# Slot lists of a top-2 expert layer put in tile order by a TensorE product, with GpSimd's tile loop written out

**Trace summary.** How to read it: one execution, slowest core, us unless ns; L and a number is a source line. 1 busy time by engine, 2 the same in 40 slices (tenths; PEclk the granted TensorE clock), 3 DMA queues, 4 the chain that set the end, 5 groups by cost and what they waited for, 6 DMA issues and landing times.

```text
span 463.9 us, 8460 instructions
## 1 busy us (share of the span) xinstructions
PE 339.0 (73%) x2178; PEld 212.4 (46%) x2179; DVE 276.5 (60%) x765; ACT 212.3 (46%) x352; POOL 295.8 (64%) x420
## 2 busy tenths in 40 slices
PE   0548677766676678363476999999999999999940
PEld 0435645654465546233363555544544544454420
DVE  3695999999999996867681443433333343334310
ACT  2765768665867598347700232323222222322220
POOL 1584356956695659938755377767666766676641
PEclk9957779777988588667667999999999999999995
DMA  8646612950293036423504256665666556656651
GB/s 260 229 132 220 188 46 84 311 199 28 77 322 120 4 132 213 153 93 135 181 5 117 43 97 97 108 105 105 95 109 112 97 97 109 114 94 98 110 68 23
DMA packets 33203, 57.17 MB, mean 123 GB/s; under 512 B 2912, under 2 KB 13408, under 8 KB 33184
## 3 DMA queue, kind: packets, MB, share of 16 engines
q0 software_dynamic: 8736, 20.77, 26.1%
q1 hardware_dynamic: 24448, 36.17, 23.4%
HBM read 38.19 MB, written 18.74 MB: 123 GB/s over the span
## 4 chain that ended last, share of the span: by engine, by line
DMA 27%; DVE 13%; issue 12%; POOL 7%; POOLq 4%; PE 4%; ACT 1%; DVEq 0%; ACTq 0%
DMA out<-arena 26%; POOL gate_cell L953 3%; DVE arena L542 3%; POOLq L1060 2%; DVE arena L529 2%; POOLq L1086 1%; DVE arena L456 1%; DVE bank L410 1%; DVE bank L463 1%; POOL arena L976 1%; PE bank L1247 1%; DMA arena<-rows,arena 1%; POOL out L1089 1%; PE bank L1241 1%; PE bank L1242 1%
## 5 line engine op out<-in xcount | busy, mean ns | idle before, releaser
L1119 PE MATMUL bank<-consts,arena 128*128 128x128 f32 x384 | 72.2, 348 | 37.0 <-ACT arena L840 12.1
L1119 PEld LDWEIGHTS bank<-consts,arena 128*128 128x128 f32 x384 | 58.6, 179 | 49.3 <-issue 28.3
L953 POOL TENSOR_TENSOR gate_cell<-consts 128x1 f32<-128x1 f32 x123 | 44.0, 357 | 51.5 <-DMA out<-arena 34.4
L1089 POOL DMA_INDIRECT out<-arena x39 | 63.0, 1615 | 16.2 <-issue 14.2
L1241 PE MATMUL bank<-w,arena 128*128 x156 | 60.4, 387 | 6.5 <-issue 6.0
L1242 PE MATMUL bank<-w,arena 128*128 x156 | 60.1, 386 | 0.0
L788 DVE COPY arena<-bank 128x256 int32<-128x256 int32 x39 | 16.6, 425 | 64.1 <-PE bank L1270 64.1
L774 DVE COPY arena<-bank 128x512 int32<-128x512 int32 x39 | 27.0, 691 | 39.3 <-PE bank L1235 39.3
L927 ACT ACTIVATE arena<-bank 128x256 f32<-128x256 f32 x39 | 15.0, 384 | 76.0 <-PE bank L1247 76.0
L939 ACT ACTIVATE arena<-bank,arena 128x512 f32<-128x512 f32 x39 | 26.8, 686 | 42.7 <-DMA out<-arena 42.4
L1067 POOL DMA_INDIRECT arena<-rows,arena x39 | 40.0, 1025 | 6.1 <-issue 0.7
(11 more groups left out here) (146 smaller groups left out, 744.7 us busy)
## 6 DMA issues: line engine op xcount, KB each, us to landing
arena<-in_L_ffn_w SPq DMA_DIRECT2D x24, 512.0 KB, 3.9
arena<-in_x SPq DMA_DIRECT2D x7, 1024.0 KB, 7.2
rows<-arena SPq DMA_DIRECT2D x4, 1056.0 KB, 4.2
arena<-in_fside_BxS2xS SPq DMA_DIRECT2D x4, 1024.0 KB, 6.6
out<-arena SPq DMA_DIRECT2D x4, 1024.0 KB, 6.5
arena<-in_ctx SPq DMA_DIRECT2D x4, 512.0 KB, 3.4
arena<-in_x SPq DMA_DIRECT2D x4, 256.0 KB, 3.7
arena<-rows,arena POOLq DMA_INDIRECT x39, 3.9
```

The lines of the kernel that those rows point to most:

```text
L953: return nc.gpsimd.tensor_tensor(gate_cell[:, c:c + 1], one, one, ALU.mult)
L1089: pool.indirect_dma_start(out_rows, bass.IndirectOffsetOnAxis(idx_s[:, q_:q_ + 1], 0), yo[s], None, compute_op=ALU.add).then_inc(scattered ...
L1119: ins = nc.tensor.transpose(ps[:, i * P:(i + 1) * P], src[:, i, c * P:(c + 1) * P], ident)
```

**Starting point.**

| what | value |
|---|---|
| time, median of 3 runs | 464.29 us (463.41 to 467.6) |
| the profiled execution: time, span | 465.67 us, 463.9 us |
| TensorE products, busy | 339.0 us (73%) |
| VectorE, busy | 276.5 us (60%) |
| GpSimd, busy | 295.8 us (64%) |
| ScalarE, busy | 212.3 us (46%) |
| from 120 to 180 us (front): VectorE busy, granted clock | 55.52 of 60 us, 0.83 |
| from 320 to 370 us (tiles): TensorE busy, granted clock, DMA share | 47.34 of 50 us, 1.00, 0.62 |
| scatter-adds, GpSimd DMA_INDIRECT L1089 | 39, from 261.1 to 452.3 us |

**Computes.**

```python
x = x + jnp.tanh(g_xattn[0]) * xattn(layernorm(x), fside, ctx)      # B,T,D = 4,512,512; quantised gate/up and down
xt = layernorm(x).reshape(-1, C)                                    # 2048 tokens, C = 512
logits = xt @ w_router                                              # E = 8
top_vals, top_idx = jax.lax.top_k(logits, 2)
probs = jax.nn.softmax(top_vals, axis=1)
w = jnp.zeros((N, E)).at[jnp.arange(N)[:, None], top_idx].add(probs)
h = silu(einsum('nc,ecf->enf', xt, w1)) * einsum('nc,ecf->enf', xt, w3)   # F = 256
y = einsum('enc,ne->nc', einsum('enf,efc->enc', h, w2), w)
x = x + jnp.tanh(g_ffn[0]) * y
```

**Patch.** The slots are no longer a permutation of all tokens: each of a token's two choices gets a place (tile and slot), and the one-hot products sum into one table of 128 codes (expert and tile) by 128 slots. A selection matrix made from the tile tables puts the table's rows in tile order by one product, which gives `list_g`, a column for each tile, with zero (a blank row ahead of the others) in the empty places; the gathers read it. For the scatter-adds `list_s` is the same, with the empty places of each expert's last tile filled by tokens that aren't in that tile (pads_kept, pads_placed, and 17 products on TensorE). GpSimd's tile program is written out for all 39 tiles with fixed columns, without the index copies and the operations that gated them. The scatter-add of an expert's last tile now also waits for the one before it. The product that orders the lists stands ahead of the 80 transposes.

```diff
+            iota = consth[:, H_IOTA:H_IOTA + P]
+            def hot_slots(k):
+                nc.vector.tensor_tensor(oh_slot[:, k * NT:(k + 1) * NT, :], iota.unsqueeze(1).to_broadcast([P, NT, P]),
+                                        slot_of[:, k * NT:(k + 1) * NT].unsqueeze(2).to_broadcast([P, NT, P]),
+                                        ALU.is_equal).then_inc(oh_ready, 1)
+            def hot_codes(k):
+                for i in range(NT):
+                    n = k * NT + i
+                    nc.vector.scalar_tensor_tensor(oh_code[:, n, :], iota, code_of[:, n:n + 1],
+                                                   tok_code[:, i:i + 1].to_broadcast([P, P]),
+                                                   ALU.is_equal, ALU.mult).then_inc(oh_ready, 1)
...
                 ps = full(dve, b, ("pre", 0))
-                step(nc.vector.tensor_tensor(pre_rank, ps[:, 0:BE].rearrange("p (a b) -> p a b", a=NT), idle, ALU.add))
-                after()
-                step(nc.vector.tensor_tensor(rank, pre_rank, over_tiles(taken_n[:, :]), ALU.add))
+                step(nc.vector.tensor_tensor(rank, ps[:, 0:BE].rearrange("p (a b) -> p a b", a=NT),
+                                             over_tiles(taken_n[:, :]), ALU.add))
                 after()
                 read(nc.vector.tensor_tensor(taken_n[:, :], ps[:, BE:BE + E], taken_n[:, :], ALU.add), ("pre", 0))
-                step(nc.vector.tensor_scalar(q, rank, 1.0 / P, -127.5 / 256, ALU.mult, ALU.add))
+                step(nc.vector.tensor_tensor(ranked.rearrange("p (k i) e -> p k i e", k=2),
+                                             firsts.rearrange("p (k i) e -> p k i e", k=2),
+                                             rank.unsqueeze(1).to_broadcast([P, 2, NT, E]), ALU.mult))
+                after()
+                step(nc.vector.tensor_reduce(pos, ranked, AX.X, ALU.add))
+                after()
+                step(nc.vector.tensor_scalar(q, pos, 1.0 / P, -127.5 / 256, ALU.mult, ALU.add))
                 after()
                 step(nc.vector.tensor_scalar(tile_of, q, MAGIC, MAGIC, ALU.add, ALU.subtract))
                 after()
-                step(nc.vector.scalar_tensor_tensor(slot_of, tile_of, -float(P), rank, ALU.mult, ALU.add))
-                qe = flat(tile_of).unsqueeze(2).to_broadcast([P, BE, LT])
-                its = consth[:, H_IT:H_IT + LT].unsqueeze(1).to_broadcast([P, BE, LT])
-                ti = tile_is[:, :, :, :].rearrange("p i e a -> p (i e) a")
-                step(nc.vector.tensor_tensor(ti, its, qe, ALU.is_equal))
+                step(nc.vector.scalar_tensor_tensor(slot_of, tile_of, -float(P), pos, ALU.mult, ALU.add))
+                step(nc.vector.scalar_tensor_tensor(code_of[:, :].rearrange("p (k i) -> p k i", k=2),
+                                                    choices(idf[:, :, :]), float(LT),
+                                                    tile_of.rearrange("p (k i) -> p k i", k=2), ALU.mult, ALU.add))
                 after()
                 assert n[0] == PLACES
...
                     b_out(b)
                     b_stats(b)
-                    b_hot(range(2, 4))
-                    b_hot(range(4, 6))
+                    hot_codes(0)
                 if f is not None:
                     f_h(f)
                 if b is not None:
-                    b_hot(range(6, E))
+                    hot_codes(1)
...
-            step(nc.vector.tensor_scalar(t_expert, cnt, float(E - 1), None, ALU.min))
-            step(nc.vector.tensor_scalar(t_wcol, cnt, float(D), None, ALU.add))
             step(nc.vector.scalar_tensor_tensor(tmp_t, cnt, float(LT), tiles1, ALU.mult, ALU.add))
             step(nc.vector.tensor_tensor(tmp_t, tmp_t, fst, ALU.subtract))
-            step(nc.vector.tensor_scalar(mirror, tmp_t, -1.0, 2.0 * E * LT, ALU.mult, ALU.add))
-            nc.vector.scalar_tensor_tensor(t_list, tmp_t, -1.0, mirror, ALU.add, ALU.min).then_inc(r_tables, 1)
+            nc.vector.tensor_scalar(sel16[:, 0:TCOLS], tmp_t, consts[:, C_P1:C_P1 + 1], None,
+                                    ALU.is_equal).then_inc(r_codes, 1)
             dve.wait_ge(slots_last, 1)
             taken(dve, B - 1, ("slot", 0))
-            nc.vector.tensor_tensor(slots, bank[0][:, 0:E * LT], flat(slot_sum[:, :, :]), ALU.add).then_inc(r_slots, 1)
+            nc.vector.tensor_tensor(table16, bank[0][:, 0:P], slot_sum[:, :], ALU.add).then_inc(r_codes, 1)
+            step(nc.vector.tensor_scalar(t_expert, cnt, float(E - 1), None, ALU.min))
+            nc.vector.tensor_scalar(t_wcol, cnt, float(D), None, ALU.add).then_inc(r_tables, 1)
+            dve.wait_ge(lists_made, 1)
+            nc.vector.tensor_copy(list_g, bank[1][:, 0:TCOLS]).then_inc(r_lists, 1)
+            step(nc.vector.scalar_tensor_tensor(spare, cnt, float(E), consts[:, C_SPARE:C_SPARE + TCOLS],
+                                                ALU.is_ge, ALU.mult))
             step(nc.vector.scalar_tensor_tensor(begins, fst, 1.0, tiles1, ALU.add, ALU.is_equal))
-            step(nc.vector.tensor_scalar(te[:, E - 1:E], te[:, E - 1:E], LT - (TILES - NTOK * 2 // P) + 0.5, None, ALU.is_ge))
-            step(nc.vector.tensor_scalar(tmp_t, cnt, float(E), te[:, E - 1:E], ALU.is_ge, ALU.mult))
-            step(nc.vector.tensor_tensor(begins, begins, tmp_t, ALU.max))
+            step(nc.vector.tensor_tensor(begins[:, 0:TCOLS - 1], begins[:, 0:TCOLS - 1], begins[:, 1:TCOLS], ALU.max))
             step(nc.vector.scalar_tensor_tensor(begins, begins, 16.0, consts[:, C_TURN:C_TURN + TCOLS], ALU.mult, ALU.add))
             nc.vector.tensor_scalar(t_turn, begins, 16.0, None, ALU.max).then_inc(r_turns, 1)
             dve.wait_ge(r_tables, 1)
+            def pads_kept():
...
+                nc.vector.tensor_scalar(pad_keep16, flat(in_last), -1.0, 1.0, ALU.mult, ALU.add).then_inc(pad_kept, 1)
+                step(nc.vector.tensor_tensor(last_e, te, full_e, ALU.subtract))
+                after()
+                step(nc.vector.tensor_tensor(last_e, last_e, incl, ALU.mult))
+                after()
+                step(nc.vector.tensor_tensor(pad_is, tiles1.unsqueeze(1).to_broadcast([P, E, TCOLS]),
+                                             last_e.unsqueeze(2).to_broadcast([P, E, TCOLS]), ALU.is_equal))
+                after()
+                for i in range(2):
+                    nc.vector.tensor_tensor(pad_code[:, i * E:(i + 1) * E, 0:TCOLS], pad_is,
+                                            tok_code[:, i:i + 1].unsqueeze(2).to_broadcast([P, E, TCOLS]),
+                                            ALU.mult).then_inc(pad_ready, 1)
+                dve.wait_ge(pad_prefix, 1)
+                step(nc.vector.tensor_tensor(pad_at, bank[6][:, 0:2 * E].rearrange("p (a b) -> p a b", a=2),
+                                             over_e.unsqueeze(1).to_broadcast([P, 2, E]), ALU.add))
+                after()
+                step(nc.vector.scalar_tensor_tensor(pad_at, in_last, 1024.0, pad_at, ALU.mult, ALU.add))
+                after()
+            def pads_placed():
+                for n in range(4):
+                    nc.vector.tensor_tensor(pad_slot[:, n * NT:(n + 1) * NT, :], iota.unsqueeze(1).to_broadcast([P, NT, P]),
+                                            flat(pad_at)[:, n * NT:(n + 1) * NT].unsqueeze(2).to_broadcast([P, NT, P]),
+                                            ALU.is_equal).then_inc(pad_ready, 1)
+                dve.wait_ge(pads_made, 1)
+                nc.vector.scalar_tensor_tensor(list_s, bank[6][:, P:P + TCOLS], -1.0, spare,
+                                               ALU.add, ALU.add).then_inc(r_places, 1)
...
+            pads_kept()
             x_to_sbuf(0, 0)
             x_to_sbuf(1, 1)
+            pads_placed()
             h_tile(0, 0)
             tiles(dve, tile)
...
-                    pool.wait_ge(r_place, b * PLACES + PLACES)
-                    ti = tile_is[:, :, :, :].rearrange("p i e a -> p (i e) a")
-                    tok = columns(consth, H_TOK, b).rearrange("p i e -> p (i e)").unsqueeze(2).to_broadcast([P, BE, LT])
-                    passed(7)
-                    nc.gpsimd.tensor_tensor(ti, ti, tok, ALU.mult).then_inc(tok_done, 1)
...
-            pool.wait_ge(r_tables, 1)
-            pool.wait_ge(r_slots, 1)
+            pool.wait_ge(r_lists, 1)
+            pool.wait_ge(blank_st, 16)
             pool.wait_ge(rows_st, 1 + 16 * B)
             pool.wait_ge(x1_st, 16 * B)
-            def list_column(g):
-                col = pool.value_load(nth(t_list[0:1, :], g), min_val=0, max_val=E * LT - 1)
-                return slots[:, bass.ds(col, 1)]
             def gather(g, q_):
-                nc.gpsimd.tensor_copy(idx_g[:, q_:q_ + 1], list_column(g)).then_inc(idx_g_done, 1)
-                pool.wait_ge(idx_g_done, g + 1)
-                passed(1)
-                pool.indirect_dma_start(xg[q_], None, rows, bass.IndirectOffsetOnAxis(idx_g[:, q_:q_ + 1], 0)
```

(158 more changed lines are left out.)

53 lines of the change are left out of this document (23 added, 30 removed).

**Forecast.** The prediction took GpSimd's own tile program, not a transfer, to bound the tiles, with TensorE's 4.55 us as the limit afterwards. Its sum was 464.3 - 18 - 5 + 2.3 = 443.6, given as 444 us, range 437 to 454.

**Effect.** New time over old: 0.9578, so faster.

The kernel went from 465.01 us (median of 4 runs) to 445.33 us (4 runs, 444.4 to 447.39); the ratio is 0.9578, 95% interval 0.9518 to 0.9637. The profiled execution of the changed kernel took 444.56 us, with a span of 442.6 us.

The account below looks back on a forecast made before the run.

Parts of the forecast that it names:

- GpSimd's own 5.11 us a tile: 39 expert tiles: GpSimd's program sets the pace; written out it needs 3.5 to 4 us, TensorE limits, 18 us less.
- The extra turn waits: Last tile of each expert: waits cost GpSimd some tenths each, absorbed, as buffers return after 9.1 us and landings take 4.9.
- The front, 5 us less: Routing front: cheaper one-hot comparisons and shorter placement save VectorE 2 to 2.5 us per batch, 5 us over three batches.
- VectorE, being nearly always busy, is the limit there: Front: VectorE is nearly always busy, so 2 to 2.5 us less of its time per batch shortens the kernel.
- The handover from routing to tiles, 2.3 us more: Between routing and first tiles: handover grows by 2.3 us, from a later TensorE start and the pad products.
- a later start behind the warming transposes: Handover: the 80 transposes start only behind the list product, about 239, end near 247; TensorE starts 0.7 us later.
- the products that make the pads: Handover: the 17 pad products between the first tiles add 1.6 us.

**Why the prediction was right in its total and wrong in two of its terms.**

- **The main cause, measured: GpSimd's program had become longer than TensorE's tile, and the change made it much shorter, above all by dropping two awaited index copies.** The prediction said that GpSimd's own 5.11 us a tile, not a transfer, set the pace, that the written-out program would need 3.5 to 4 us, and that TensorE's 4.55 us would be the limit: 18 us less. GpSimd's free tile came out at 3.19 us, shorter than forecast, which changed nothing, as TensorE's was the limit: the scatter-adds were 4.56 us apart on average over 38 intervals, and the kernel spent 18.1 us less between the second tile and the last scatter-add, of 21.3 us between the two profiled executions. With GpSimd's old program alone put back the kernel took 464.69 us (445.33 with the change, 465.01 before). With the two copies alone put back it took 461.65 us, with the three gating operations alone 444.9 us, with both 462.77 us. So the new slot lists and the other engines' parts made nearly none of the gain by themselves; they made it possible to drop the copies. No run dropped the copies under the old lists.
- **The extra turn waits** (the scatter-add of an expert's last tile now also waits until the one before it has landed). Forecast: some tenths each, absorbed, because of the output buffers. Nearly absorbed they were: TensorE lost 1.5 us in all. But the size was wrong: such a tile takes GpSimd 5.57 us, 2.4 us more than a free one and a whole microsecond more than TensorE's 4.56, and what made up for it were the tiles of 3.19 us that follow. With the copies back and a free tile of 4.65 us, only 0.10 over the limit, the same waits are never made up: the mean is 5.03 us and the kernel loses 16 us. The waits keep two accumulating transfers with a token in common apart. The Trainium skill, "DMA: Bandwidth & Descriptors", section "Rules for kernel authors", has it that when another accumulating transfer writes the same bytes between the read and the write of the first, that write is lost; no run here left the waits out.
- **The front, 5 us less: the first failed term.** The step that failed is that VectorE, being nearly always busy, is the limit there, so that 2 to 2.5 us fewer per batch count in full (for three batches that is 6 to 7.5 us; the sum took 5 without saying why). VectorE had less to do as forecast (134.4 us busy from 60 to 222 us, 142.0 before), but it then waited for the router's values ahead of the ranking (1.15, 1.06, 3.81 and 7.83 us in the four steps, against 0, 0, 3.53 and 6.27 us before). Up to the last ranking the change gave 1.3 us; another 1.8 us came behind it, where the one-hot matrices and placement of the last batch stand on the path. 3.1 us in place of 5. With 8.2 us of one-hot work added to VectorE in the front the kernel took 445.37 us, so that work isn't on the path there. What sets the pace of the front in VectorE's place no run decided.
- **The handover from routing to tiles, 2.3 us more (0.7 for a later start behind the warming transposes, 1.6 for the products that make the pads): the second failed term.** Measured from the start of the tables to the SiLU of the second tile it became 0.6 us shorter. The later start came about (0.9 us against a forecast of 0.7, though the forecast's own figures, transposes from 239 for 7.56 us against a start at 246.87, give none), the pad products too (1.0 against 1.6, for which the forecast gave no row). What was missing is TensorE's clock: before, the first products ran at half the clock behind an idle stretch of 4 us; now the transposes end as the tiles begin and the products run at full clock: 2.80 us from the first product to the SiLU of the first tile instead of 5.17 (247.00 to 249.80, 249.32 to 254.49). This isn't a gain of that place for the transposes: moved back ahead of the product that orders the lists, the kernel took 444.3 us, since the products then are slow again but begin 0.8 us earlier and hide the wait for the pads. From the start of the tables to the SiLU of the second tile it took 22.89 us so, 22.86 in the changed kernel and 23.41 before: what one place for the transposes gains in clock it gives up in the later start and the wait for the pads, and in neither did the stretch grow.
- The two misses offset each other by luck, 1.9 us too much gain in the front and 2.9 us too much loss in the handover, and so the total, 444 us forecast and 445.33 us measured, looks better than its parts.

**What to carry to other kernels.**

Work out for each engine how long its program needs for one round when nothing holds it, with what its sequencer has to await in it, and compare that with the round of the engine that should be the limit; being 0.1 us over it already cost 16 us here, because irregular waits are made up only by an engine that has room, and 1.4 us of room took all but 1.5 us of them. A small copy whose result the same engine's next issue awaits costs not only its 0.2 us but also the register read and the issue that it keeps from running beside the instruction ahead (1.1 us here, behind the copy that had such a read after it; 0.2 us in all for the other). A high busy share over a stretch is no proof that the engine is on the path: look at what it waits for just ahead of the step that the next stage needs.

**What the runs showed that was not expected.**

- The wait for one index copy left GpSimd idle for 1.37 us between gather and scatter-add, against 0.30 us without it, and two index copies made the tile 1.46 us longer; three gating operations that nothing awaits made it 0.32 us longer, though in the old program they and the copies look alike in the timeline.
- The chain of waits put 27% of the old kernel's span down to the landing of scatter-adds, most of them landings that the next scatter-add didn't ask for; without the copies, and with more turn waits than before, it was 9%. A releaser inferred for an engine that is reading a register can be the wrong one.
- After 4 us of idleness the granted clock was still 1.00 in the idle stretch and 0.50 when the products ran; after transposes that filled it, it was 1.00. Here most of the 2.4 us at stake vanished in another wait.
